# Four-layer image kernel: ScalarE's and VectorE's order in conv1, later second averages, folds within conv1, layer 0's split in threes

## The edit

On TensorE the first average of norm 3 moves into the middle of layer 1's chunk 0, and the second averages of norms 3, 0 and 1 come two chunks after the first, not one; norm 1's variance and its fold come one pair step later. The splits of layer 3 start one chunk earlier (at chunk 0). The splits of layer 0 go three chunks at a time and end within layer 1, so the stores to `shifted` and the gathers follow them. In conv1 both engines take the previous chunk's Hb parts first. The folds of norm 0 and norm 3 move from behind conv1 into it. In a transform step VectorE multiplies by the mask first. Layer 0's first product also waits for the edges' evictions.

```diff
 def split3_with(k):
-    return range(3 * (k - 1), 3 * k) if 1 <= k <= K1 // 3 else ()
+    return range(3 * k, 3 * k + 3) if 0 <= k < K1 // 3 else ()
 def split0_with(k):
-    return range(2 * k, 2 * k + 2) if 0 <= k < K0 // 2 else ()
+    return range(3 * k, min(3 * k + 3, K0)) if 0 <= k <= K0 // 3 else ()
...
 # TensorE, layer1(i, k, back)
+                for t, (lhs, rhs) in enumerate(terms):
+                    if back and k == 0 and t == len(terms) // 2:
+                        average(3, b, 0)
+                    mm = nc.tensor.matmul(bank(PS[k % CB], n * W), lhs, rhs, start=t == 0, stop=t == len(terms) - 1)
...
 # TensorE, iteration
                     layer1(i, k, back)
-                    if back and k < 2:
-                        average(3, b, k)
-                    if front and GN0_AT <= k < GN0_AT + 2:
-                        if back and k == GN0_AT:
+                    if back and k == 2:
+                        average(3, b, 1)
+                    if front and k == GN0_AT:
+                        if back:
                             eng.wait_ge(gv[3], due(b, 6, 6))
-                        average(0, n, k - GN0_AT)
+                        average(0, n, 0)
+                    if front and k == GN0_AT + 2:
+                        average(0, n, 1)
...
                         for c in layer0_with(q):
+                            if c == 0:
+                                eng.wait_ge(ed_act, due(i, 5 * EDGES, 5 * EDGES))
                             layer0(n, c)
-                        if q == GN1_AT + 1:
+                        if q == GN1_AT + 2:
                             average(1, n, 1)
...
 # ScalarE, conv1
                 for k in range(K0):
+                    if k >= 1:
+                        conv1_hi(i, k - 1)
+                    conv1(i, k)
+                    if back and k < FFT_C1:
+                        spectrum_step(b, FFT_L1 + FFT_GAP + k)
                     if k + 7 < K1:
                         split2(i, buf, k + 7)
-                    conv1(i, k)
-                    if k >= 1:
-                        conv1_hi(i, k - 1)
-                    if back and k < FFT_C1:
-                        spectrum_step(b, FFT_L1 + FFT_GAP + k)
-                    if front:
-                        for c in split0_with(k + K1 - GN0_AT - 2):
-                            split0(n, c, not back)
+                    if front and k == FFT_C1 + 1:
+                        fold(0, n, P0w[:, 0, :], M0[:, :])
+                    if back and k == FFT_C1 + 2:
+                        fold(3, b, P3w[:, 0, :], M3[:, :])
                     for e in edges_with(k):
                         edges(i, buf, e, not back)
...
                 conv1_hi(i, K0 - 1)
-                if front:
-                    fold(0, n, P0w[:, 0, :], M0[:, :])
-                if back:
-                    fold(3, b, P3w[:, 0, :], M3[:, :])
...
 # VectorE, spectrum_step: the mask product stands ahead of z1's lo part
+                g = s - 1
+                if 0 <= g < FFTS:
+                    eng.wait_ge(f_mm[1], due(b, FFTS, g + 1))
+                    v.tensor_tensor(zm[...], ..., ALU.mult).then_inc(f_mask, 1)
                 g = s
                 if g < FFTS:
                     eng.wait_ge(f_hi[0], due(b, FFTS, g + 1))
...
 # VectorE, layer 1: center(3) at k == 0 (was 1), variance(3) at 3 (was 2), variance(0) at GN0_AT + 3 (was + 2),
 # and the last statistics of norm 2 stand ahead of the last transform step, not behind the loop
...
 # VectorE, conv1
                 for k in range(K0):
+                    if k >= 1:
+                        conv1_lo(i, k - 1)
                     if 4 + k < K1:
                         split2(i, buf, 4 + k)
+                    conv1_h(i, k)
                     if back and k < FFT_C1:
                         spectrum_step(b, FFT_L1 + FFT_GAP + k)
-                    conv1_h(i, k)
-                    if k >= 1:
-                        conv1_lo(i, k - 1)
-                    if front:
-                        for c in split0_with(k + K1 - GN0_AT - 2):
-                            split0(n, c)
+                    if front and k == FFT_C1 + 1:
+                        fold(0, n, P0w[:, 1, :], M0[:, :], P0w[:, 0, :])
+                    if back and k == FFT_C1 + 2:
+                        fold(3, b, P3w[:, 1, :], M3[:, :], P3w[:, 0, :])
```

More of the change, by code:

```diff
@@ L433, in iteration @@
                     store_rows(b)
[L434 to L437, removed]
+                t0_after = [[u for u in range(UNITS) if GN0_AT + 2 - FFT_AT + (2 * u + 1) // 3 == s] for s in range(STEPS)]
+                gathers_from = FFT_L1 + FFT_GAP
                 done = 0
@@ L441, in iteration @@
                         spectrum_step(b, s)
-                    if front and s in t0_after:
-                        store_t0(n, t0_after[s])
+                    if front:
+                        for u in t0_after[s]:
+                            store_t0(n, u)
                     if front and s >= gathers_from:
@@ L529, in layer1 @@
             def layer1(i, k, back):
+                b = i - 1
                 s0, n = chunk(k)
@@ L538, in layer1 @@
                     eng.wait_ge(l1_ev, due(i, K1, k - CB + 1))
-                products(bank(PS[k % CB], n * W), conv_terms(PKw, lambda which, dx, part: win(A, s0 - 1 + which, n, part, dx - 1)))\
-                    .then_inc(l1_mm, 1)
+                terms = conv_terms(PKw, lambda which, dx, part: win(A, s0 - 1 + which, n, part, dx - 1))
+                for t, (lhs, rhs) in enumerate(terms):
+                    if back and k == 0 and t == len(terms) // 2:
+                        average(3, b, 0)
+                    mm = nc.tensor.matmul(bank(PS[k % CB], n * W), lhs, rhs, start=t == 0, stop=t == len(terms) - 1)
+                mm.then_inc(l1_mm, 1)
             def conv1(i, k):
@@ L948, in iteration @@
                     if front:
-                        if q == GN1_AT + 4:
+                        if q == GN1_AT + 5:
                             fold1(n)
@@ L1101, in spectrum_step @@
                 inv = 1.0 / MSCALE
+                g = s - 1
+                if 0 <= g < FFTS:
+                    eng.wait_ge(f_mm[1], due(b, FFTS, g + 1))
+                    v.tensor_tensor(zm[:, g % 2, :, :], bass.AP(PF[1], 0, [[512, H], [W, PLANES], [1, MASKED]]),
+                                    bass.AP(MA, 0, [[MASKED, H], [0, PLANES], [1, MASKED]]), ALU.mult).then_inc(f_mask, 1)
                 g = s
@@ L1108, in spectrum_step @@
                 if 0 <= g < FFTS:
-                    eng.wait_ge(f_mm[1], due(b, FFTS, g + 1))
-                    v.tensor_tensor(zm[:, g % 2, :, :], bass.AP(PF[1], 0, [[512, H], [W, PLANES], [1, MASKED]]),
-                                    bass.AP(MA, 0, [[MASKED, H], [0, PLANES], [1, MASKED]]), ALU.mult).then_inc(f_mask, 1)
                     eng.wait_ge(f_hi[1], due(b, 2 * FFTS, 2 * g + 1))
@@ L1143, in iteration @@
                 for k in range(K1):
-                    if back and k == 1:
+                    if back and k == 0:
                         center(3, b)
@@ L1148, in iteration @@
                             split3(b, 1 - buf, c)
-                    if back and k == 2:
+                    if back and k == 3:
                         variance(3, b)
@@ L1162, in iteration @@
                             center(0, n)
-                        if k == GN0_AT + 2:
+                        if k == GN0_AT + 3:
                             variance(0, n)
+                    if k == K1 - 1:
+                        eng.wait_ge(l1_ev, due(i, K1, K1))
+                        stats1(2, i, buf, K0 - 1)
+                        stats1(2, i, buf, K0)
+                        aggregate(2, i)
                     if back and k >= FFT_AT:
@@ L1169, in iteration @@
                             split0(n, c)
[L1170 to L1173, removed]
                 if back:
@@ L1219, in iteration @@
                             center(1, n)
-                        if q == GN1_AT + 2:
+                        if q == GN1_AT + 3:
                             variance(1, n)
-                        if q == GN1_AT + 3:
+                        if q == GN1_AT + 4:
                             fold1(n)
@@ L1373, in iteration @@
                 for q in range(PAIRS):
-                    if front and q == GN1_AT + 3:
+                    if front and q == GN1_AT + 4:
                         inverse(1, n)
```

## What the kernel has to compute

```python
def _gn(v, G=32, eps=1e-5):                       # per image and pair of channels
    g = v.reshape(B_, G, C_ // G, H_, W_)
    m = mean(g, (2, 3, 4)); s = var(g, (2, 3, 4))
    return ((g - m) / sqrt(s + eps)).reshape(v.shape)

x = x + L0(_gn(x))   # each channel shifted by its own offset (up to 3), then a 64x64 channel product + bias
x = x + L1(_gn(x))   # one 3x3 kernel, the same for every channel
x = x + L2(_gn(x))   # u + bn(conv3x3(prelu(bn(conv3x3(u))))) + upsampled Haar edge of u
x = x + L3(_gn(x))   # rfft2, high-pass mask, product with the transform of a 3x3 weight over channels, irfft2, + bias
```

## The kernel as it stood

| | us |
|---|---|
| time before, median of 3 (lowest to highest) | 9083.85 (9064.79 to 9094.58) |
| profiled execution, its own time | 9079.63 |
| its span | 9077.7 |
| TensorE matmuls (PE) busy | 8237.5 (91%) |
| VectorE (DVE) busy | 5162.5 (57%) |
| ScalarE (ACT) busy | 4074.2 (45%) |
| GpSimd (POOL) busy | 2138.8 (24%) |
| mean granted TensorE clock | 0.961 of full |
| DMA engines busy, most slices | 0.5 |

### One profiled run, no edit

The page is one execution under the profiler, slowest core; times in us unless marked ns, Lnnn a source line. Parts: engine busy times, 40 slices in busy tenths (PEclk is TensorE's granted clock), DMA queues, the critical chain, the costliest instruction groups (busy, mean ns, idle before and its releaser), DMA issues.

```text
span 9077.7 us, 232953 instructions
## 1 busy us (share of the span) xinstructions
PE 8237.5 (91%) x88960; PEld 4881.4 (54%) x88960; DVE 5162.5 (57%) x9877; ACT 4074.2 (45%) x8130; POOL 2138.8 (24%) x2282
## 2 busy tenths in 40 slices
PE   3999999999999999999999999999999999999996
PEld 1555555555555555555555555555555555555555
DVE  3555565555665555665555655556655566655552
ACT  1444553444544445544445434445444455444442
POOL 1122221222212222212222212222122222122221
PEclk9999999999999999999999999999999999999998
DMA  4454555555545555555545455555555555555434
GB/s 97 91 109 103 112 110 117 114 104 106 119 107 119 107 106 111 110 117 116 107 100 118 107 118 112 104 107 114 112 119 107 106 112 111 116 116 109 102 63 93
DMA packets 2001382, 982.67 MB, mean 108 GB/s; under 512 B 1966037, under 2 KB 1966790, under 8 KB 2000198
## 3 DMA queue, kind: packets, MB, share of 16 engines
q1 hardware_dynamic: 1729350, 847.22, 44.8%
q10 hardware_dynamic: 270848, 119.57, 6.3%
HBM read 544.12 MB, written 528.73 MB: 118 GB/s over the span
## 4 chain that ended last, share of the span: by engine, by line
PE 64%; DVE 13%; issue 7%; ACT 7%; DMA 6%; SPq 2%; ACTq 0%; POOL 0%; DVEq 0%; POOLq 0%
PE PS L498 36%; PE PS L627 15%; PE PS L622 12%; DMA rows<-stage 4%; ACT z L762 2%; DVE ST L989 2%; DVE z L1122 1%; DVE Hb L1088 1%; ACT leak L762 1%; DVE z L1117 1%; DVE stage L1033 1%; DVE zm L1110 1%; DVE relu L1083 1%; ACT Hb L762 1%; SPq L303 1%
## 5 line engine op out<-in xcount | busy, mean ns | idle before, releaser
L627 PE MATMUL PS<-Hb,P2w 64*64 64x448 f16 x25920 | 1958.4, 349 | 108.7 <-DVE P3w L1062 107.2
L622 PE MATMUL PS<-Y,P3w 64*64 64x448 f16 x25920 | 1901.2, 351 | 32.1 <-DMA Y<-rowsy 19.4
L498 PE MATMUL PS<-A,PKw 128*128 128x448 f16 x8640 | 1686.7, 353 | 72.7 <-issue 65.4
L498 PE MATMUL PS<-A,P1w 128*128 128x448 f16 x8064 | 1619.7, 353 | 14.5 <-DVE P1w L1062 14.2
L627 PEld LDWEIGHTS PS<-Hb,P2w 64*64 64x64 f16 x25920 | 1147.8, 107 | 658.5 <-issue 190.9
L762 ACT ACTIVATE last_tmp<-PS,PR 128x448 f32<-128x448 f32 (+1 forms) x480 | 294.7, 614 | 2439.6 <-PE PS L622 2439.6
L622 PEld LDWEIGHTS PS<-Y,P3w 64*64 64x64 f16 x25920 | 1132.1, 107 | 445.8 <-issue 139.9
L498 PEld LDWEIGHTS PS<-A,PKw 128*128 128x128 f16 x8640 | 819.1, 99 | 857.4 <-issue 143.0
L1097 DVE SCALAR_TENSOR_TENSOR X<-PS,PC,X 128x448 f32<-128x448 f32 (+1 forms) x480 | 317.0, 661 | 1585.7 <-PE PS L627 1585.6
L498 PEld LDWEIGHTS PS<-A,P1w 128*128 128x128 f16 x8064 | 772.8, 96 | 789.3 <-issue 22.6
L989 DVE BATCH_NORM_STATS2 ST<-X 128x6 f32<-128x448 f32 (+1 forms) x1792 | 1051.2, 611 | 60.5 <-issue 47.0
(11 more groups left out here) (91 smaller groups left out, 9099.2 us busy)
## 6 DMA issues: line engine op xcount, KB each, us to landing
shifted<-stage SPq DMA_DIRECT2D x448, 232.0 KB, 4.0
moved<-shifted SPq DMA_DIRECT2D x2048, 50.8 KB, 2.2
A<-moved SPq DMA_DIRECT2D x448, 232.0 KB, 7.1
planes<-rows SPq DMA_DIRECT2D x512, 203.0 KB, 3.8
rowsy<-ystage SPq DMA_DIRECT2D x512, 199.5 KB, 3.3
X<-x SPq DMA_DIRECT2D x448, 224.0 KB, 4.1
Y<-rowsy ACTq DMA_DIRECT2D x352, 256.5 KB, 4.4
rows<-stage SPq DMA_DIRECT2D x384, 232.0 KB, 4.4
```

The lines of the kernel that those rows point to most:

```text
L498: mm = nc.tensor.matmul(dst, lhs, rhs, start=opens and t == 0, stop=t == len(terms) - 1)
L622: mm = nc.tensor.matmul(acc, lhs, rhs, start=opens[0] and t == 0, stop=closes[0] and t == n1 - 1)
L627: mm = nc.tensor.matmul(acc, lhs, rhs, start=opens[1] and t == n1, stop=closes[1] and t == n1 + n2 - 1)
```

## Forecast, written ahead of the run

TensorE, busy 91% of the span, bounds the kernel; 14 us per image regained, less 3.5 us for new waits, is 10.5 us times 30 images, 315 us off 9084: 8770 us, with 8660 to 8890 us 8 times in 10.

## Measured

The changed kernel takes 8537.81 us (median; 8532.45 to 8547.2), the kernel before took 9079.46 us in runs beside it.

The account below looks back on a forecast made before the run.

Parts of the forecast that it names:

- That TensorE bounds the kernel and its short waits are the gain: Whole kernel: TensorE is busy 91% of the span and loses only a handful of short waits for VectorE inside an image.
- The fold of norm 3, 3.5 us and 1.5 us of low clock per image: Behind conv1: moving the fold into conv1 removes TensorE's whole 3.5 us wait and 1.5 us of low clock per image.
- Norm 1's second average, 1.9 us: Pair steps: the average waits 1.9 us per image; given one more pair step, that wait goes.
- Norm 0's first average, 3.3 us and no clock: Wait for statistics behind layer 3's splits on VectorE: 3.3 of 4.4 us per image goes, no clock lost.
- The transform steps, 3.8 us with clock: Transforms' waits of 4.5 and 1.6 us per image: about half, 3 us, goes, with perhaps 0.8 us of low clock.
- The deduction of 3.5 us per image for new waits: Taken off for layer 0's bursts of three splits between transform steps and for splits catching up with stage buffers' stores.

## Looking back

### Why the forecast had the direction right and the size wrong

**Main cause.** The change takes away waits of TensorE for VectorE and ScalarE, and adds none of weight. Between the two traces TensorE's busy time fell by 207 us at the same number of instructions, with the granted clock up from 0.961 to 0.980 (about 185 us), and 331 of the 538 us between the spans are idle time that is gone. Kernels with a part of the change undone priced the parts: folds behind conv1 +132 us, the mask product second and conv1's old order together +181 us, norm 1's averages one pair step apart +77 us, layer 3's splits and the averages of norms 3 and 0 as before +60 us, layer 0's split in twos +32 us. One part seems to have cost time: with norm 2's last statistics back behind layer 1's last transform step the kernel took 8519.6 us, 18 us less, though the intervals of the two overlap. Together these are 464 of the 542 us.

**That TensorE bounds the kernel and its short waits are the gain** was right: layer 1 with transform steps and conv1's second part, which had no waits, kept their 29 and 36 us, and every stage in which TensorE had waited for them got shorter.

**The fold of norm 3, 3.5 us and 1.5 us of low clock per image: nearly right.** With the folds put back behind conv1 alone the kernel took 8670.1 us, 4.3 us more per image (2.5 us of wait, 1.9 us of clock). Between before and after the pair steps lost 7.7 us per image, of which the 3.5 us wait for the fold and the 1.9 us wait of norm 1 are 5.4 us.

**Norm 1's second average, 1.9 us: right, a little small.** With it one pair step behind the first again, and nothing else undone, the kernel took 8614.6 us, 2.5 us more per image: the forecast left out the 0.8 us of low clock behind the wait.

**Norm 0's first average, 3.3 us and no clock: too large, from a row of two waits.** Layer 1's first eight chunks lost 1.8 us per image, and with layer 3's splits and the averages of norms 3 and 0 as before the kernel took 8597.5 us, 2.0 us more per image. The 4.4 us per image from which the forecast took 3.3 were two waits: 2.9 us for norm 0 in layer 1, and 1.5 us for norm 2's first average behind it. The forecast also assumed that splits started 3.5 us earlier bring norm 0's statistics 3.5 us earlier. The statistics stand behind splits that wait for the landing of a store from the stage buffers (7.93 us in the chain of one image), and the wait for them went from 2.9 to 1.8 us per image. Nor was the clock untouched there, as one stretch had suggested: behind this wait TensorE was at half clock for 2.1 us per image before, 1.4 us after, and 3.3 us with these parts undone. Norm 2's wait did go, but the wait for z1's lo part grew in the same stretch.

**The transform steps, 3.8 us with clock: the step that was sized at half.** The transforms of layer 3 gave 3.4 us per image in the steps between layer 1 and conv1 and 4.0 us in conv1. The forecast took half of the wait time per image (4.5 us for z2's last lo part, 1.6 us for z1's), as if two waits would shrink in proportion. In conv1 it was no sum of waits but a rate: for four chunks in a row ScalarE and VectorE went round a ring of 6.7 us for a chunk and its step, where TensorE needs 5.83 us. Once the ring no longer bounds them, its whole cost is gone. With the mask product second and conv1's old order together the ring was back, conv1 was 2.9 us longer per image and the kernel took 8718.4 us; with the mask product second alone it took 8624.6 us, with conv1's old order alone 8535.5 us, and in both conv1 ran without a wait. The other 1.1 us of conv1's 4.0 stay open. In the steps between layer 1 and conv1 TensorE's idle time hardly moved (5.0 to 4.5 us), while half clock fell from 8.2 to 3.8 us: 2.2 us from the clock, against the 0.8 us forecast. The Trainium skill, in "TensorE: Matmul & The Clock Gate", section "HAM oscillation — how this bites in real kernels", counts the cost of a low clock as half of the time spent at it; here (710 - 340) / 2 = 185 us beside 207 us less busy time agrees with that to within 22 us.

**The deduction of 3.5 us per image for new waits: wrong.** It took 105 us off the forecast gain, and no row showed such a wait. None came: layer 1 with its bursts of three splits kept its 29.3 us, and with the split back in twos the kernel took 8569.5 us, 32 us more, not less. One wait did grow, z1's lo part, from 1.6 to 4.1 us per image, but it took the place of two others in the same stretch, for z2's last lo part and for norm 2's average.

**The ends were left out.** Multiplied by 30 images, the forecast gave nothing to image 0 and the last stretch, where 35 us came.

In sum, per image: 3.5 us for new waits that didn't come, 3.6 us too little for the transform steps and 0.8 for the pair steps, 1.5 us too much for layer 1, together 6.4 us; the sum was 10.5 us and, within the rounding of these figures, 16.8 us came.

### What to carry to other kernels

Where two engines off the critical one hand work to each other in every step, compare the period of their ring (one instruction's start to its next start in the chain) with the bounding engine's own work in a step: if it is longer, look for a reorder that brings it under. Here either of two did, and in conv1 the second gave nothing more. Price a short wait of TensorE with the half clock that follows it, and read both by stage and over many images: a row can hold the waits of two stages, and one image can miss the low clock. A cost that no row shows shouldn't be taken off the sum in full; it belongs to the range.

### What the runs showed that was not expected

A wait of 1.9 us in each image put TensorE at half clock for another 1.6 us (the kernel with norm 1's average put back), and one of 2.5 us for another 3.8 us (folds put back). In the steps between layer 1 and conv1, idle time that hardly changed (5.0, 4.5 and 4.4 us per image) went with 8.2, 3.8 and 1.5 us at half clock in the kernel before, the changed one, and the one with norm 2's statistics moved back: there the low clock didn't follow the sum of the idle time. What it followed was not settled.

GpSimd's copies of two columns in `ystage` took 831 ns before and 328 ns after in the mean, while VectorE's lo parts of `A` went from 664 to 774 ns. This goes with conv1's order: with the old order put back alone they took 773 and 688 ns, with the mask product second as well 741 and 664 ns, but with the mask product second alone 329 and 797 ns. VectorE is busy 240 us less with conv1's old order alone than in the changed kernel (5159.7 and 5399.9 us), at the same time of the whole, so none of it was on the path. What lengthens these instructions was not tried.
